# Two-layer decoder: score and maxima products of the second layer in four column tiles, and a trimmed causal diagonal

**Trace summary.** How to read it: one execution, slowest core, us unless ns; L and a number is a source line. 1 busy time by engine, 2 the same in 40 slices (tenths; PEclk the granted TensorE clock), 3 DMA queues, 4 the chain that set the end, 5 groups by cost and what they waited for, 6 DMA issues and landing times. The chain is left out here.

```text
span 3341.4 us, 45425 instructions
## 1 busy us (share of the span) xinstructions
PE 2966.9 (89%) x15822; PEld 1295.8 (39%) x15823; DVE 2076.8 (62%) x4240; ACT 1604.4 (48%) x2122; POOL 225.1 (7%) x295
## 2 busy tenths in 40 slices
PE   6586978999997898799999999999999999559993
PEld 3364552333334455133333333333333332336662
DVE  4334137777774234778888888888888887312224
ACT  2123313655664222256666666666666667313331
POOL 3002100000001001210000000000000000030003
PEclk9788988999999899699999999999999999779996
DMA  5412032011000002412121112111111110430012
GB/s 152 108 39 89 0 100 74 1 35 36 1 1 2 34 0 78 121 40 58 30 58 48 34 48 53 29 38 51 41 41 41 41 41 21 166 116 31 31 34 83
DMA packets 112721, 171.00 MB, mean 51 GB/s; under 512 B 17882, under 2 KB 88427, under 8 KB 112147
## 3 DMA queue, kind: packets, MB, share of 16 engines
q1 hardware_dynamic: 109460, 160.11, 17.1%
q0 software_dynamic: 3072, 8.39, 0.8%
HBM read 127.63 MB, written 40.51 MB: 50 GB/s over the span
## 5 line engine op out<-in xcount | busy, mean ns | idle before, releaser
L1283 DVE TENSOR_REDUCE d_part_max<-d_ps_m 128x1 f32<-128x512 f32 (+1 forms) x1964 | 1131.3, 631 | 165.8 <-PE d_ps_m L1271 147.4
L1589 ACT ACTIVATE d_prob<-d_ps_s 128x1024 f32<-128x1024 f32 x928 | 899.4, 1021 | 407.9 <-PE d_ps_s L1459 400.4
L1271 PE MATMUL d_ps_m<-k_st,q_st 97*128 97x512 bf16 (+1 forms) x1324 | 469.0, 363 | 20.5 <-DVE d_part_max L1283 16.7
L1459 PE MATMUL d_ps_s<-q_st,k_st 98*128 98x512 bf16 x1276 | 428.2, 382 | 6.1 <-ACT d_prob L1589 4.2
L679 DVE TENSOR_REDUCE x_part_max<-x_att_ps_m 128x1 f32<-128x512 f32 (+2 forms) x578 | 318.5, 588 | 113.1 <-PE x_att_ps_m L658 60.8
L917 ACT ACTIVATE x_att_prob<-x_att_ps_s 128x1024 f32<-128x1024 f32 x296 | 291.4, 1022 | 178.2 <-PE x_att_ps_s L801 89.5
L1271 PEld LDWEIGHTS d_ps_m<-k_st,q_st 97*128 97x128 bf16 x1324 | 125.5, 97 | 427.5 <-DVE d_part_max L1283 318.8
L1476 PE MATMUL d_ps_o<-d_prob,a_values 128*32 128x512 f32 x2048 | 273.6, 606 | 0.0
L1271 PE MATMUL d_ps_m<-q_st 97*128 97x512 bf16 (+1 forms) x640 | 226.2, 363 | 2.4 <-DVE d_part_max L1283 0.7
L1476 PE MATMUL d_ps_o<-d_prob,x_values 128*32 128x512 f32 x1664 | 221.7, 604 | 0.4 <-ACT d_prob L1589 0.4
L801 PE MATMUL x_att_ps_s<-q_st,k_st 98*128 98x512 bf16 x592 | 206.7, 382 | 3.4 <-ACT x_att_prob L917 1.8
(11 more groups left out here) (326 smaller groups left out, 3238.0 us busy)
## 6 DMA issues: line engine op xcount, KB each, us to landing
k_st<-parts_k SPq DMA_DIRECT2D x90, 256.0 KB, 5.7
k_st<-parts_k SPq DMA_DIRECT2D x90, 208.0 KB, 4.7
l_w<-in_l_w SPq DMA_DIRECT2D x16, 1024.0 KB, 11.6
q_st<-parts_q SPq DMA_DIRECT2D x48, 256.0 KB, 4.8
q_st<-parts_q SPq DMA_DIRECT2D x192, 64.0 KB
q_st<-parts_k SPq DMA_DIRECT2D x30, 256.0 KB
q_st<-parts_k SPq DMA_DIRECT2D x30, 208.0 KB
parts_q<-a_proj_parts SPq DMA_DIRECT2D x16, 384.0 KB, 2.5
```

Of the source, the lines that this page charges most:

```text
L1271: pe.matmul(bank[:, 0:w], self.query(s, h, ROW_MASK + 1, a * P, P), self.key(s, h, ROW_MASK + 1, k, w), start=True, stop=True).then_inc(s_ ...
L1283: dve.tensor_reduce(self.part[:, h * QT + a, i:i + 1], bank[:, 0:w], AX.X, ALU.max).then_inc(s_read, 1)
L1459: mm = pe.matmul(ps_s[u][:, hh, :], maxima.key(s, h, ROW_MAX + 1, kt * P, P), maxima.query(s, h, ROW_MAX + 1, 0, QC), start=True, stop=True)
L1589: act.activation(prob[:, p % 2, 2 * u:2 * u + 2, :], ps_s[u][:, :, :], ACT.Exp, scale=scale).then_inc(s_prob, 1)
```

**Old kernel.**

| what | value |
|---|---|
| median of three runs | 3341.07 us (3337.25 to 3341.98) |
| the profiled execution's own time | 3343.19 us |
| its span | 3341.4 us |
| PE, DVE, ACT busy over the span | 2966.9, 2076.8, 1604.4 us |
| stretch 2000 to 2200 us (second layer's stream): PE, DVE, ACT busy | 198.27, 172.26, 138.37 us |
| granted TensorE clock in that stretch | 1.00 |
| span of the exponentials of the causal stage | 551.4 to 1029.2 us |

**Reference program.**

```python
x = _layernorm(x + _L0_attn_ref(x, ...))            # band of 64, 8 heads of 32
x = _layernorm(x + _L0_xattn_ref(x, ctx_1024, ...)) # causal mask, 16 heads of 16
x = _layernorm(x + _L0_ffn_ref(x, ...))
x = _layernorm(x + _L1_attn_ref(x, ...))            # full, 16 heads of 16
x = _layernorm(x + _L1_xattn_ref(ctx_1024, ctx_1024, x, mask, ...))  # full, user mask
x = _layernorm(x + _L1_ffn_ref(x, ...))             # top 2 of 8 experts
# every attention, per head:
attn = softmax(where(mask, q @ k.T * scale, -inf)); out = attn @ v
```

**Patch.** Score and maxima products of the second layer are each split by the columns of the stationary operand into four matmuls of 32 columns, one for each column tile. In the causal stage of the first layer a pair on the diagonal leaves out the queries that lie before its keys, in scores, exponential and value product, and the mask product covers only the 128 queries of the diagonal block.

```diff
+    def first_query(self, c, kt):
+        return max(kt - QT * c, 0) * P if self.kind == "causal" else 0
...
-    c["causal_k"] = sb("causal_k", [P, 2 * QC], BF16)
+    c["causal_k"] = sb("causal_k", [P, P], BF16)
...
-            select(c["causal_k"][:, :], ALU.is_ge, NEG, -off, [[1, 2 * QC]], -1)
+            select(c["causal_k"][:, :], ALU.is_ge, NEG, 0, [[1, P]], -1)
...
     # attend, scores
-                        diag = at.kind == "causal" and kt >= QT * c
-                        mm = pe.matmul(bank[:, hh, :],
+                        q0 = at.first_query(c, kt)
+                        mm = pe.matmul(bank[:, hh, q0:QC],
                                        k_st[0:ROW_MAX + 1, bass.ds(slot(g), 1), h, kt * P:(kt + 1) * P],
-                                       q_st[0:ROW_MAX + 1, bass.ds(slot(g), 1), h, c * QC:(c + 1) * QC],
-                                       start=True, stop=not diag)
-                        if diag:
-                            off = QC - P - P * (kt - QT * c)
-                            mm = pe.matmul(bank[:, hh, :], cst["ident_bf"][:, :],
-                                           cst["causal_k"][:, off:off + QC], start=False, stop=True)
+                                       q_st[0:ROW_MAX + 1, bass.ds(slot(g), 1), h, c * QC + q0:(c + 1) * QC],
+                                       start=True, stop=True)
+                        if at.kind == "causal" and kt >= QT * c:
+                            mm = pe.matmul(bank[:, hh, q0:q0 + P], cst["ident_bf"][:, :], cst["causal_k"][:, :],
+                                           start=False, stop=True, skip_group_check=True)
...
     # attend, times_v
+                    q0 = at.first_query(c, kt)
                     for j in range(GH):
-                        mm = pe.matmul(ps_o[32 * j:32 * j + 32, :], v_grp[:, kt, j, :], prob[:, k % 2, j, :],
+                        mm = pe.matmul(ps_o[32 * j:32 * j + 32, q0:QC], v_grp[:, kt, j, :],
+                                       prob[:, k % 2, j, q0:QC],
                                        start=(i == 0), stop=(i == n - 1), skip_group_check=True)
...
     # attend, scalar engine
-                            act.activation(prob[:, k % 2, 2 * u:2 * u + 2, :], bank[:, :, :], ACT.Exp,
+                            q0 = at.first_query(c, at.key_tiles(c)[i])
+                            act.activation(prob[:, k % 2, 2 * u:2 * u + 2, q0:QC], bank[:, :, q0:QC], ACT.Exp,
                                            scale=scale).then_inc(s_prob, 1)
...
     # StepMaxima.product
-        pe.matmul(bank[:, 0:w], self.query(s, h, ROW_MASK + 1, a * P, P), self.key(s, h, ROW_MASK + 1, k, w),
-                  start=True, stop=True).then_inc(s_product, 1)
+        for q in range(0, P, COLUMNS):
+            mm = pe.matmul(bank[q:q + COLUMNS, 0:w], self.query(s, h, ROW_MASK + 1, a * P + q, COLUMNS),
+                           self.key(s, h, ROW_MASK + 1, k, w), start=True, stop=True)
+        mm.then_inc(s_product, 1)
...
+COLUMNS = 32
...
     # decoder_attention, scores
-                    mm = pe.matmul(ps_s[u][:, hh, :], maxima.key(s, h, ROW_MAX + 1, kt * P, P),
-                                   maxima.query(s, h, ROW_MAX + 1, 0, QC), start=True, stop=True)
+                    for k in range(0, P, COLUMNS):
+                        mm = pe.matmul(ps_s[u][k:k + COLUMNS, hh, :],
+                                       maxima.key(s, h, ROW_MAX + 1, kt * P + k, COLUMNS),
+                                       maxima.query(s, h, ROW_MAX + 1, 0, QC), start=True, stop=True)
```

**Predicted.** TensorE was taken to set the pace in the second layer's stream. From 3341 us, 90 us for the stream (130 less VectorE's share) and 40 us for the causal stage gave 3211 us, range 3130 to 3310.

**Effect.** New time over old: 0.9654, so faster.

| | before | after |
|---|---|---|
| median | 3341.53 us (4 runs) | 3224.86 us (3221.22 to 3230.19, 4 runs) |
| span of the profiled execution | 3341.4 us | 3224.2 us |
| causal stage, first to last exponential start | 551.4 to 1029.2: 477.8 us | 548.6 to 975.0: 426.4 us |
| from there to the stream's first exponential | 374.7 us | 379.5 us |
| second layer's stream, first to last exponential start | 1403.9 to 2862.8: 1458.9 us | 1354.5 to 2742.6: 1388.1 us |

The ratio is 0.9654, with a 95% interval of 0.9637 to 0.9671: 3.5% faster, 117 us. By the spans 51.4 us came from the causal stage and 70.8 us from the stream; the part between them took 4.8 us more.

The account below looks back on a forecast made before the run.

Parts of the forecast that it names:

- 90 us of the second layer's stream: Second layer's stream: 130 us saved by all products in column tiles, less what VectorE, 86% busy, gives back; counted as 90 us.
- column tiles stream side by side: Stream's value products: eight passes overlap four at a time, 1.0 us for what would be about 3.5 us one by one.
- The way to a slower kernel: Fourfold score and maxima instructions may not issue inside 0.22 us; at 0.30 us, 297 us more, near 3470 us; slower: 0.13.
- the change of shape is the price: Around the stream's value products: changing tile shape loses 0.16 us going in and about 0.12 us coming out.
- nearly 0.28 us goes from each of 464 pairs: Second layer's stream: all products in column tiles save nearly 0.28 us a pair, 130 us over 464 pairs.
- the product ahead of the value products was taken to run out in full: Going into value products: a 0.38 us product runs out where its follower would start after 0.22, losing 0.16 us.
- The idle time of the value products' weight loads: Value weight loads sit idle on "issue" 136.9 us in 371 waits, about 0.37 us each, read as the shape change's price.
- VectorE gives some of it back: Second layer's stream: VectorE, 86% busy, returns part of the 130 us, leaving 90 us.
- the trim brings 40 us: Causal stage, 13 of 37 pairs of a group diagonal: narrower mask, scores, exponentials and values, maxima work staying; 40 us saved.
- The 33 us of shorter mask products: Causal stage, TensorE: mask products shrink from 512 to 128 columns, about 0.16 x 208 = 33 us.
- 37 us were counted on ScalarE: Causal stage: narrower exponentials, 1022 ns at full width, save 48 pairs x 2 x 1.02 x 0.375 = 37 us.

**Why the prediction was right, and where it was not.**

The forecast was 3211 us, from 3341 by 90 us of the second layer's stream and 40 us of the causal stage; measured were 3224.86 us. The causes are as forecast. TensorE sets the pace in both stages. In the second layer's stream it paid for changing the shape of its tiles around every value product; with score and maxima products in the tiles of 32 columns that the value products already use, a pair with no other work in it takes 2.61 us instead of 2.85, and this alone brought 63.9 us. In the causal stage the trim took columns off TensorE, and this alone brought 51 us.

- **That column tiles stream side by side: right.** Four bf16 matmuls of 32 columns took the same 0.22 us as one of 128, and four f32 value passes 0.43 us, as one whole f32 matmul of 512 moving columns does. The way to a slower kernel, that the fourfold instructions could not be issued in that time, did not come about.
- **That the change of shape is the price: right.** With only the scores in tiles, beside whole maxima products, shapes alternate eight times a pair: 3.49 us a pair, 0.11 us a change, and 3566 us in one run. With tiles of 64 beside value tiles of 32 the kernel took 3376.0 us, 1.0% more than before, with pairs back at 2.86 us. The Trainium skill states this in "TensorEngine Tiling (Array Packing)", under "Key Properties": changing the tiling mode drains the engine, changing the tile within a mode does not. The runs agree that a change costs time and a next tile of the same shape does not, and put 0.10 to 0.14 us on one change.
- **That nearly 0.28 us goes from each of 464 pairs, 130 us: the step that failed.** Two terms of it were off. The price of the two changes is 0.24 us, not 0.28: the product ahead of the value products was taken to run out in full (0.16 us), but they start 0.31 us after it instead of 0.21, which is 0.10 us; coming out costs 0.14 us and was put at 0.12. And the price is saved only where nothing of 128 columns is woven in. Of 462 measured distances between value products 346 are such, and they fell from 1007.4 to 938.4 us with the column tiles alone; the other 116, which hold a transpose, an output product or a projection, went from 446.8 to 446.3 us. They have two changes as before, only at another product: 238 in all before and 232 after. The column tiles alone brought 63.9 us, against the 90 of the sum. The idle time of the value products' weight loads, 136.9 us, was read as a sign of this price, but it is none: with the change it stood ahead of the loads of the score and maxima products, 166 us from 1600 to 2700 us, and did not go away.
- **That VectorE gives some of it back: right in kind, wrong in weight.** The sum put 40 us on it. VectorE does slow the stream, by 37 us in the kernel before (1458.9 us, and 1422.1 with every maxima reduction halved), but it slows it by as much with the tiles (1389.2 and 1351.6 us): with halved reductions the tiles still brought 62.3 us. Of their gain VectorE took 7 us within the 346 pairs that hold no such other work (a gain of 0.221 us each with the halved reductions, of 0.199 us without). So the 40 us stood, by luck, where in truth the woven products kept about 28 us (116 x 0.24, an estimate).
- **That the trim brings 40 us: the mechanism right, the size low.** Alone it brought 51 us (3290.8 us). The 33 us of shorter mask products were counted on TensorE, but the narrower scores and values were not, while 37 us were counted on ScalarE, which has slack there (61% busy, TensorE 99.6%). By the column counts TensorE lost 33 us of mask, 16 us of scores and 16 us of values, 65 us in all, an estimate from 0.22 us for 512 columns of bf16 and 0.87 us for the eight value passes of a pair; 14 of it did not show in the time. Of these, 9 us are new idle time of TensorE, which stood still for 2.9 us of this stage before and for 11.8 us with the trim; the largest part, 4.0 us in four waits, is for the row of maxima of the next chunk, for which TensorE did not wait before. Where the other 5 us went is open, and lies within what the estimate can be off.

So the forecast was near because two errors went opposite ways: the stream was put 26 us too high with the tiles alone, the trim 11 us too low. Not settled is the small cost outside the two stages: from the causal stage to the stream it was 374.7 us before, 382.1 with the tiles alone, 376.9 with the trim alone and 379.5 with both. Maxima products in tiles stand next to 128-column projections there, and at seven places a projection starts 0.32 us after such a product instead of 0.23, and the next such product 0.52 us after the projection's last matmul instead of 0.43. That is 1.3 us in all; kernels that differ only elsewhere also spread by 2 us.

**What to carry to other kernels.**

When TensorE is busy without a break, look at the starts of neighbouring matmuls of different tile shapes: each change costs 0.10 to 0.14 us here, and with a change on both sides of every value product it was 8% of a pair. The cure is one shape for everything in the inner loop, here the narrow one, since four narrow tiles ran as fast as a whole array; half a cure (one of two alternating kinds, or another width) made this kernel 7% (in one run) and 1% slower. Before multiplying the saving by the number of iterations, count those that hold work of another shape: there the change only moves.

**What the hardware showed that was not expected.**

- A group of four 32-column bf16 matmuls is 0.39 to 0.40 us long where one of 128 columns is 0.38, and both kinds start 0.22 us apart. The Trainium skill, in "TensorE: Matmul & The Clock Gate", Part 3 ("Packing small matmuls"), gives about 4 ns for each further tile; 0.01 to 0.02 us for three of them agrees.
- The instructions of the whole kernel rose from 45425 to 68849 and the bytes of one instruction queue from 1.90 to 3.41 MB, with no visible cost to the stream's pace.
- The transposes that turn the maxima have a stationary operand of only 16 columns, and they behave as a 32-column shape: in the untrimmed causal stage such a one starts 0.31 us after a whole mask product, and the whole product behind it 0.15 us later, where a whole product of the same 128 moving columns is followed after 0.06 us. Next to tiles of 32 the price is gone: in the stream before, value products start 0.01 us after such a transpose (first two rows), and the score product behind it starts 0.155 us later when it is whole and at most 0.01 us later when it is in tiles (13 places each).

```profile
2201.78 0.22 PE L1265 MATMUL d_ps_m<-ident_bf,d_neg_max 128*16 128x128 bf16 x1 [0.36 <-DVE d_part_max L1283]
2201.79 1.07 PE L1476 MATMUL d_ps_o<-d_prob,a_values 128*32 128x512 f32 x8
...
749.92 0.38 PE L807 MATMUL x_att_ps_s<-causal_k,ident_bf 128*128 128x512 bf16 x1
750.23 0.22 PE L648 MATMUL x_att_ps_m<-ident_bf,x_neg_max 128*16 128x128 bf16 x1
750.38 0.39 PE L801 MATMUL x_att_ps_s<-q_st,k_st 98*128 98x512 bf16 x1
...
750.83 0.22 PE L658 MATMUL x_att_ps_m<-k_st,q_st 97*128 97x128 bf16 x1
750.89 0.22 PE L665 MATMUL x_att_ps_m<-causal_q,ident_bf 128*128 128x128 bf16 x1
```
